# Order of the row phase and of two 1x1 chunks in a fused convolution, FFT and attention kernel

### What is the reference?

```python
# x: (16, 512, 64, 64) float32; MID = 256, HEADS = 8
xr = einsum('bchw,oc->bohw', x, reduce_w) + reduce_b            # 1x1, 512 -> 256
xr = depthwise_conv3x3(xr, dw_w) + dw_b                         # zero padding
xr = relu((xr - bn_mean) * bn_gamma / sqrt(bn_var + eps) + bn_beta)
fft_feat = fft2(xr, norm='ortho')
qkv = fft_feat.reshape(B, HEADS, 32, 4096)
qn = qkv / max(norm(qkv, axis=-1), 1e-12)
attn = softmax((einsum('bhcn,bhdn->bhcd', qn, qn) * temperature).real)
out = ifft2(einsum('bhcd,bhdn->bhcn', attn, qkv.real), norm='ortho').real
g = sigmoid(relu(mean(xr, (-2, -1)) @ gate_w1.T + gate_b1) @ gate_w2.T + gate_b2)
fwm = ifft2(fft_feat * fft2(g[:, :, None, None] * xr)).real
y = einsum('bchw,oc->bohw', concatenate([out, fwm], 1), post_w) + post_b + x
```

### Which lines change?

The row phase takes its eight groups in the order 4, 5, 6, 7, 0, 1, 2, 3, so that it begins with image rows 16 to 47 and row 0, and it begins when three quarters (`MIDDLE`) have their ReLU. The last six of the 64 tap operations are done by VectorE at the first three groups (3, 2, 1), and the last quarter's ReLU and squares by ScalarE within the row phase. The copies of wrapped rows and the first two even sums come ahead of the row phase (`middle_rows`), and the blocks of the even part are cut anew. `A` 0 moves from behind the sixth `D1` to behind `G` 6, and `A` 1 to behind `G` 7 and `CS`, so both lie between the last row transform and the first column transform. `D4` 1 comes directly behind `D4` 0. While the first image is loaded, 15 taps go between its chunks (`LEAD_TAPS`). The third load of the next x moves from group 3 to group 5 of the writes, and the fourth behind the first two column reads. The squares' unused output goes to another PSUM bank.

```diff
-CONV_PER_POST = [1, 3] + [1, 4] * 6 + [2, 0]
+CONV_PER_POST = [1, 2] + [1, 3] * 6 + [2, 1]
+ROW_TAPS = [3, 2, 1]
+LEAD_TAPS = {3: 3, 4: 3, 5: 3, 6: 3, 7: 3}
+MIDDLE = NCONV - 1
...
+def row_group(p):
+
+    return (p + NG // 2) % NG
...
-        if g == 6:
-            reduce_next(0)
     order += [("G", 5), ("D1", 7), ("G", 6)]
+    reduce_next(0)
+    order += [("G", 7), ("CS", 0)]
     reduce_next(1)
-    order += [("G", 7), ("CS", 0)]
...
-    order += [("E0", 0), ("D4", 0), ("E1", 0), ("P0", 0), ("P1", 0), ("D4", 1)]
+    order += [("E0", 0), ("D4", 0), ("D4", 1), ("E1", 0), ("P0", 0), ("P1", 0)]
...
-            q = blk % 3
-            return (blk // 3, 1024 * q, 1024) if q < 2 else (blk // 3, 2048, S)
+
+            first, n = ((17, 16), (1, 16), (0, 1))[blk // CT]
+            return blk % CT, S * first, S * n
...
-                    if g in (3, 7):
-                        next_x(2 if g == 3 else 3)
+                    if g == 5:
+                        next_x(2)
...
                 read_tiles(cols, columns, 1, cols_full)
+                next_x(3)
                 next_x(4)
...
                         if i == 0:
+                            pe.wait_ge(relu_done, MIDDLE * CT + NCONV * CT * b)
+                        if row_group(i) == NG - 1:
+                            pe.wait_ge(wrapped, 2 * (b + 1))
+                        if i == NG // 2:
                             pe.wait_ge(relu_done, NCONV * CT * (b + 1))
-                        if i == NG - 1:
-                            pe.wait_ge(wrapped, 2 * (b + 1))
                         k = begin(u)
                         for n in range(4):
...
-            for j in range(NCONV):
+            for j in range(MIDDLE):
...
-                        if i < E_BLOCKS:
-                            t, start, n = e_block(i)
-                            act.wait_ge(e_sum, 2 * (i + 1) + 2 * E_BLOCKS * b)
-                            nc.scalar.activation(eh[:, t, start:start + n], esum[:, i % 2, 0:n],
+                        for blk in {0: (0,), 1: (1,), 4: (2,), 5: (3,), 6: (4, 5)}.get(i, ()):
+                            t, start, n = e_block(blk)
+                            act.wait_ge(e_sum, 2 * (blk + 1) + 2 * E_BLOCKS * b)
+                            nc.scalar.activation(eh[:, t, start:start + n], esum[:, blk % 2, 0:n],
                                                  ACT.Copy).then_inc(e_high, 1)
-                        if i == 2 and not last:
+                        if i == 3 and not last:
                             next_full(0)
                             for half in range(2):
                                 split_high(0, half)
-                        if i == 6:
-                            act.wait_ge(small, small_at("tsq", b))
-                            nc.scalar.activation(nrm[:], tsq[:], ACT.Sqrt).then_inc(nrm_ready, 1)
...
+                        if i == 1:
+                            relu(MIDDLE, CONV_OPS * NCONV * b)
+                        if i in (2, 3):
+                            squares(MIDDLE, NCONV * CT * b, [i - 2])
+                        if i == 6:
+                            act.wait_ge(small, small_at("tsq", b))
+                            nc.scalar.activation(nrm[:], tsq[:], ACT.Sqrt).then_inc(nrm_ready, 1)
...
+            def middle_rows(b):
+
+                dve.wait_ge(relu_done, MIDDLE * CT + NCONV * CT * b)
+                nc.vector.tensor_copy(xr[:, :, S, :], xr[:, :, 0, :]).then_inc(wrapped, 1)
+                nc.vector.tensor_copy(xr[:, :, S + 1, :], xr[:, :, S // 2 - 1, :]).then_inc(wrapped, 1)
+                for blk in range(CT):
+                    even_sum(blk, b)
+
+            lead = 0
             for k in range(NCH):
                 for half in range(2):
                     split_low(k, half, 2 * k + half + 1)
-            for n in range(CONV_OPS * NCONV):
+                for _ in range(LEAD_TAPS.get(k, 0)):
+                    conv_step(lead, 0, 0, chunks=True)
+                    lead += 1
+            for n in range(lead, CONV_OPS * MIDDLE):
+                conv_step(n, 0, 0, chunks=True)
+            middle_rows(0)
+            for n in range(CONV_OPS * MIDDLE, CONV_OPS * NCONV - sum(ROW_TAPS)):
                 conv_step(n, 0, 0, chunks=True)
 
             def batch(b, last):
...
                     if kind == "T1":
-                        if i == 0:
+                        if i in (1, 2):
+                            even_low(i - 1)
+                        if i < len(ROW_TAPS):
+                            for _ in range(ROW_TAPS[i]):
+                                conv_step(row_tap[0], CONV_OPS * NCONV * b, CT * NCONV * b)
+                                row_tap[0] += 1
+                        if i == 3:
                             dve.wait_ge(relu_done, NCONV * CT * (b + 1))
-                            nc.vector.tensor_copy(xr[:, :, S, :], xr[:, :, 0, :]).then_inc(wrapped, 1)
-                            nc.vector.tensor_copy(xr[:, :, S + 1, :], xr[:, :, S // 2 - 1, :]).then_inc(wrapped, 1)
                             dve.wait_ge(wrapped, 2 * (b + 1))
-                            even_sum(0)
-                            even_sum(1)
-                        elif i <= E_BLOCKS:
-                            even_low(i - 1)
-                            if i + 1 < E_BLOCKS:
-                                dve.wait_ge(e_low, i + E_BLOCKS * b)
-                                even_sum(i + 1)
-                        if i == 2:
+                            even_sum(2, b)
+                            even_sum(3, b)
                             next_low(0)
-                        if i == 4:
+                        if i == 5:
+                            even_low(2)
+                            even_sum(4, b)
+                        if i == 6:
+                            even_low(3)
+                            even_sum(5, b)
+                        if i == 7:
+                            even_low(4)
+                            even_low(5)
+                        if i == 6:
                             dve.wait_ge(stats, 2 * NCONV * CT * (b + 1))
                             step(nc.vector.tensor_reduce(tot[:], sums[:], AX_X, ALU.add), "tot")
                             step(nc.vector.tensor_reduce(tsq[:], ssq[:], AX_X, ALU.add), "tsq")
+                    elif kind == "D1":
                         if i == 7:
...
                             p = 2 * i + half
                             for n in range(conv_before(p), conv_before(p + 1)):
                                 conv_step(n, conv_base, centre_base)
+                            if p == 2 * NCH - 2:
+                                middle_rows(b + 1)
```

More of the change, by code:

```diff
@@ L393, in write_rows @@
                 for h in range(2):
-                    sp.dma_start(scr1[2 * g + h].rearrange("s p c -> p s c"),
+                    sp.dma_start(scr1[2 * row_group(g) + h].rearrange("s p c -> p s c"),
                                  staged[S * h:S * (h + 1), g % NST].rearrange("p (s c) -> p s c", s=4)
@@ L659, in batch @@
                         if i == 0:
+                            pe.wait_ge(relu_done, MIDDLE * CT + NCONV * CT * b)
+                        if row_group(i) == NG - 1:
+                            pe.wait_ge(wrapped, 2 * (b + 1))
+                        if i == NG // 2:
                             pe.wait_ge(relu_done, NCONV * CT * (b + 1))
-                        if i == NG - 1:
-                            pe.wait_ge(wrapped, 2 * (b + 1))
                         k = begin(u)
                         for n in range(4):
-                            r = first_row(4 * i + n)
+                            r = first_row(4 * row_group(i) + n)
                             for t in range(CT):
@@ L675, in batch @@
                         mine = staged[:, i % NST].rearrange("p (s c) -> p s c", s=4)
-                        pairs = ((0, 1), (1, 0)) if i < NG - 1 else ((0, 1), (1, 0), (2, 2))
+                        pairs = ((0, 1), (1, 0)) if row_group(i) < NG - 1 else ((0, 1), (1, 0), (2, 2))
                         for t in range(CT):
@@ L682, in batch @@
                                                       half_sq[own, i % 2, C * m + P * t:C * m + P * (t + 1)],
-                                                      start=(i == 0 and t == 0 and s == 0), stop=(s == 2),
+                                                      start=(i == 0 and t == 0 and s == 0), stop=(i == NG - 1 and s == 1),
                                                       skip_group_check=True)
@@ L768, in squares @@
                         r = CONV_ROWS * j + 8 * half
-                        nc.scalar.activation(pgram[:].rearrange("p (h w) -> p h w", w=S), xr[:, t, r:r + 8, :],
+                        nc.scalar.activation(psmall[:].rearrange("p (h w) -> p h w", w=S), xr[:, t, r:r + 8, :],
                                              ACT.Square, accum_out=ssq[:, t, 2 * j + half:2 * j + half + 1]).then_inc(stats, 1)
@@ L852, in batch @@
```

(16 more changed lines are left out.)

### Where does the old version spend its time?

One profiled execution on the slowest core, in us unless ns is written; L12 is line 12 of the kernel. 1 busy time (PEld: TensorE's weight loads), 2 busy tenths in 40 slices (PEclk: granted clock), 3 DMA queues, 4 the chain that ended last, 5 costly groups with the idle time before them and its releaser, 6 DMA issues.

```text
span 3723.5 us, 45716 instructions
## 1 busy us (share of the span) xinstructions
PE 3196.8 (86%) x17184; PEld 2336.6 (63%) x17184; DVE 2706.3 (73%) x3305; ACT 2007.5 (54%) x3251; POOL 479.0 (13%) x264
## 2 busy tenths in 40 slices
PE   5498988989988899888888889899898998989979
PEld 4257576565766657566575665757666585665738
DVE  5779586796857868587785867968578685786833
ACT  4554745556465564655537455464655546556352
POOL 0002021020200202011020210202012030120302
PEclk9699998999999999999999999999999999999999
DMA  4255656565655655656556565665556565566566
GB/s 137 60 184 187 198 177 196 170 198 181 193 172 178 195 190 187 192 181 189 185 179 190 190 196 171 192 188 189 173 181 195 179 198 175 171 201 193 181 180 193
DMA packets 539355, 676.38 MB, mean 182 GB/s; under 512 B 46944, under 2 KB 440320, under 8 KB 539136
## 3 DMA queue, kind: packets, MB, share of 16 engines
q1 hardware_dynamic: 539136, 673.46, 57.6%
HBM read 404.90 MB, written 268.44 MB: 181 GB/s over the span
## 4 chain that ended last, share of the span: by engine, by line
DVE 49%; PE 28%; ACT 13%; issue 5%; DMA 5%; SPq 0%; DVEq 0%; POOL 0%; ACTq 0%
DVE xr L965 30%; PE pslot L520 18%; DVE xs L1131 6%; DVE fxl L1117 4%; DVE fxl L952 3%; DMA cols<-rows_to_columns 3%; ACT staged L851 2%; PE pslot L714 2%; ACT pix L831 2%; DVE Z L1064 2%; ACT fxh L737 2%; DVE Z L1066 2%; DMA rows_to_columns<-staged 2%; PE pslot L601 2%; ACT eh L835 1%
## 5 line engine op out<-in xcount | busy, mean ns | idle before, releaser
L965 DVE SCALAR_TENSOR_TENSOR xr<-padded,dw_sb,xr 128x1024 f32<-128x1024 f32 x1024 | 1408.8, 1429 | 1.5
L505 POOL TENSOR_TENSOR xs<-xs,turned 128x512 f32<-128x512 f32 (+1 forms) x256 | 477.8, 1869 | 3236.1 <-ACT turned L825 3186.4
L952 DVE TENSOR_TENSOR fxl<-xs,fxh 128x1024 fp32r<-128x1024 f32 x256 | 307.9, 1222 | 419.4 <-ACT fxh L737 419.2
L737 ACT ACTIVATE fxh<-xs 128x1024 fp32r<-128x1024 f32 x256 | 269.5, 1061 | 327.9 <-PE pslot L520 327.9
L520 PE MATMUL pslot<-eh,wah 128*128 128x256 f32 (+1 forms) x1152 | 344.6, 299 | 114.6 <-DVE xs L1131 65.1
L520 PE MATMUL pslot<-fxh,wrh 128*128 128x512 f32 x1024 | 422.8, 413 | 22.5 <-DVE fxl L952 22.5
L520 PE MATMUL pslot<-fxh,pwh 128*128 128x512 f32 x1024 | 415.9, 406 | 8.6 <-DVE fxl L1117 8.6
L1131 DVE SCALAR_TENSOR_TENSOR xs<-pslot,po_b,xs 128x512 f32<-128x512 f32 x512 | 358.5, 739 | 85.1 <-PE pslot L520 85.1
L824 ACT ACTIVATE turned<-pslot 128x504 f32<-128x504 f32 (+1 forms) x256 | 147.2, 575 | 502.6 <-PE pslot L520 502.6
L520 PE MATMUL pslot<-fxl,wrh 128*128 128x512 f32 x1024 | 410.4, 401 | 0.0
L520 PE MATMUL pslot<-fxh,wrl 128*128 128x512 f32 x1024 | 409.2, 400 | 0.0
(11 more groups left out here) (104 smaller groups left out, 5187.8 us busy)
## 6 DMA issues: line engine op xcount, KB each, us to landing
xs<-in_x SPq DMA_DIRECT2D x128, 1024.0 KB, 7.3
xs<-in_x SPq DMA_DIRECT2D x480, 256.0 KB, 4.0
out_y<-xs SPq DMA_DIRECT2D x480, 256.0 KB, 2.8
rows_to_columns<-staged SPq DMA_DIRECT2D x256, 256.0 KB, 3.4
cols<-rows_to_columns SPq DMA_DIRECT2D x128, 512.0 KB, 5.2
columns_to_rows<-staged SPq DMA_DIRECT2D x128, 512.0 KB, 3.3
pix<-columns_to_rows SPq DMA_DIRECT2D x128, 512.0 KB, 4.8
xs<-in_x SPq DMA_DIRECT2D x32, 192.0 KB, 4.8
```

Source lines behind the costliest of these rows:

```text
L505: nc.gpsimd.tensor_tensor(own, own, turned[:, half, :, 0:S * n], ALU.add).then_inc(even_in[half][i % 2], 1)
L737: nc.scalar.activation(fxh[:, tiles, :], xs[:, k % 2, tiles, :], ACT.Copy).then_inc(x_high, 1)
L952: nc.vector.tensor_tensor(fxl[:, tiles, :], xs[:, k % 2, tiles, :], fxh[:, tiles, :].bitcast(F32), ALU.subtract).then_inc(x_low, 1)
L965: nc.vector.scalar_tensor_tensor(out=conv_out(t, j), in0=conv_view(t, j, tap), scalar=dw_sb[:, t, tap:tap + 1], in1=conv_out(t, j), op0=AL ...
```

### How long did it take before?

| | |
|---|---|
| median of 3 runs | 3714.88 us (3713.33 to 3719.87) |
| the profiled execution | 3725.28 us |
| its span | 3723.5 us |
| TensorE matmul busy | 3196.8 us, 86% |
| VectorE busy | 2706.3 us, 73% |
| ScalarE busy | 2007.5 us, 54% |
| GpSimd busy | 479.0 us, 13% |
| mean DMA rate | 182 GB/s |
| chain that ended last | DVE 49%, PE 28%, ACT 13%, issue 5%, DMA 5% |

### What did the forecast say?

Successive limits: VectorE in output blocks, the last ReLU, ScalarE in the row phase, then exchange wait and low clock. 4 + 2 + 3 = 9 us, 8 counted over 15 handovers, plus 20: 3715 - 140 = 3575; predicted 3580 us, range 3525 to 3650.

### Did it help?

The edit saved 3.2% of the run time.

| | before | after |
|---|---|---|
| median | 3714.5 us (4 runs) | 3593.65 us (3589.57 to 3603.8, 4 runs) |
| ratio | | 0.9676, 95% interval 0.9656 to 0.9695 |
| profiled span | 3723.5 us | 3595.4 us |

The change made the kernel 121 us faster. In the two profiled executions the difference is 128 us, and the traces say when it arises. The first column transform of each image (`D2` 0) is a good mark. It starts at 191.5 us in the first image before and at 175.2 us after, and at 3580.6 and 3452.4 us in the last. So 16.3 us were won in the first image, (3580.6 - 191.5) - (3452.4 - 175.2) = 112 us in the 15 that follow, from 225.9 to 218.5 us per image, and nothing behind the last mark (142.9 and 143.0 us).

What follows compares the result with a forecast made beforehand.

Steps and rivals of the forecast that it cites:

- the prediction's 4 us for the clock: Behind the exchange gap: with both chunks there the clock holds over 12 us, 12 x (1 - 0.66) = 4 us per image.
- the six taps that leave them: Output blocks: each loses about 1.6 us of VectorE, TensorE then bounds, 4 of its 4.7 us idle time are won.
- the 7.1 us of the wait: TensorE's wait per image for the last ReLU ahead of the row phase, taken to go entirely.
- an estimated 5 us: Row phase: returns from the 7.1 us through six taps and the last ReLU stalling a full ScalarE; 2 us stay.
- Its own price for the six taps: Row phase: the six taps come back at 2.46 / 2 = 1.23 us each, with even halves between them.
- where 6 were counted: Output blocks and row phase, per image: the terms of 4 us for lighter blocks and 2 us left from the wait.
- 1 of overrun: Exchange gap: the two chunks overrun it by about 1 us, taken off the clock's 4 us, leaving 3.
- counted as about zero: Second inverse transform moved early: it only moves work between neighbours, about zero.
- some 20 us: First image: of its 74.5 us wait, 15 taps go to loading and 16 to the row phase, mostly returning; 20 stay.
- a margin of 1: Sum per image: 4 + 2 + 3 = 9 us, of which 8 were counted for 15 handovers, 120 us.
- The prediction's way to a slower kernel: Row phase: ScalarE waits for late taps, TensorE's clock falls; 10 us per image beyond the gain, about 3760 us; slower 0.04.

### Why the time was right and the account of it was not

**The main cause.** The two 1x1 chunks in the exchange gap and the second inverse transform behind the first are enough for nearly all of the gain: alone in the kernel before, they took it to 3616.43 us, 0.9723, of the 0.9676 that the whole change gives. The chunks alone gave 67 us (0.9818). About half of that is TensorE's clock: seven useless matmuls in the idle gap, and no other change, gave 31 us (0.9912). Most of the rest is the way from the first transpose to the first column transform, which the chunks shortened by 1.5 us per image because they now fill a wait. Beside the row phase's part the inverse transform is not needed: with it alone put back, the whole change took 3594.73 us.

**What the clock did.** Before the change TensorE idled 3.2 us for the first columns in the image looked at, and the 12 us that followed ran at a granted clock of 0.66, a mix of the full level of 2.4 GHz and the half level of 1.2 GHz. Column transform and chunk took 12.0 us; with the chunks in the gap they took 8.3 us at 1.00. By the Trainium skill, TensorE: Matmul & The Clock Gate, section HAM oscillation — how this bites in real kernels, a wait for DMA can put the clock down for the matmuls behind it, again at each tile. The traces agree: before the change the 16 images showed 0.65 to 0.89 in these 12 us, and with useless matmuls in the gap all of them showed 1.00. The mean before is 0.75, over the 13 images (the second to the fourteenth) that the means here are taken from. So the prediction's 4 us for the clock, 12 x (1 - 0.66), came from one of the lower images; by the mean it is 12 x (1 - 0.75) = 3.0 us, and the useless matmuls gave 2.8: TensorE's busy time from the first column transform to the next first transpose fell from 160.8 to 158.0 us, for the same matmuls.

**The output blocks.** The prediction let the six taps that leave them give 4 us per image. This nearly held. Beside the moved chunks and the early inverse transform, the stretch from the first column transform to the next first transpose fell from 174.9 to 164.3 us with the row phase's part. Of these 10.6 us, 7.1 are the wait for the ReLU that went, and 3.5 are left for the output blocks.

**The row phase.** Here the account failed. The prediction took the 7.1 us of the wait as won and let 5 us return, "an estimated 5 us", on the ground that the last ReLU stalls a full ScalarE. Its own price for the six taps, 1.23 us each, already made 7.4 us. All of the 10.6 us returned: the stretch from the first transpose to the first column transform grew from 44.2 to 54.8 us. Beside the other two parts, the row phase's part is worth 0.1 us per image (218.6 and 218.5), where 6 were counted. And ScalarE is not full: it is busy 31.2 of 40 us. It waits for VectorE, 4.2 us ahead of the last ReLU in the image looked at. VectorE's timeline in the changed kernel (start, duration, times, and in brackets the idle time before):

```profile
1650.07 1.40 DVE L1172 SCALAR_TENSOR_TENSOR xs<-pslot,po_b,xs 128x512 f32<-128x512 f32 x2
1651.39 2.47 DVE L980 SCALAR_TENSOR_TENSOR xr<-padded,dw_sb,xr 128x1024 f32<-128x1024 f32 x2
...
1654.05 1.20 DVE L992 TENSOR_TENSOR Z<-xr 128x1008 f32<-128x1008 f32 x1
...
1656.49 1.40 DVE L1172 SCALAR_TENSOR_TENSOR xs<-pslot,po_b,xs 128x512 f32<-128x512 f32 x2
1657.81 4.86 DVE L980 SCALAR_TENSOR_TENSOR xr<-padded,dw_sb,xr 128x1024 f32<-128x1024 f32 x4
1662.59 1.21 DVE L1038 TENSOR_TENSOR el<-Z,eh 128x1024 fp32r<-128x1024 f32 x1
...
1667.26 1.27 DVE L980 SCALAR_TENSOR_TENSOR xr<-padded,dw_sb,xr 128x1024 f32<-128x1024 f32 x1
1671.15 1.21 DVE L992 TENSOR_TENSOR Z<-xr 128x1008 f32<-128x1008 f32 x1 [2.62 <-ACT xr L768]
```

TensorE makes the first transpose at 1652.30 us, but VectorE still owes two output halves' share of taps, the even sums and six more taps, and runs through without a hole until 1668.5. The last ReLU ends at 1671.0, which is 18.7 us behind the first transpose. In the mean of 13 images, counted from the image's first column transform, this ReLU ends 183.9 us later, where it came after 174.6 us with the chunks and the inverse transform alone; the way from it to the next column transform shrank from 44.3 to 35.2 us. The start of TensorE moved; the ReLU on which the second half of the row phase waits came 9.3 us later, and that cancelled the start. About 5 us of this are VectorE's copies and first even sums (2.7 us, from 1653.78 to 1656.49) and two low halves of them (`el`, 1.2 us each), which came behind the last tap before and come ahead of it now.

The taps are not the only holder, though. With the six taps back between the output blocks the last tap was done 13.3 us before the ReLU ended, and still the row phase became only 2.2 us shorter (52.6), while the stretch ahead of it became 3.4 us longer (3619.1 us in all). The ReLU stands in ScalarE's order behind the first row transforms, and the first of these waits for the PSUM slot of the last output half, which VectorE empties late. With the even sums moved behind the last output half, in turn, that slot's wait more than halved, and the time stayed (3593.99 us), as the taps were still there. So two paths of nearly the same length lead to the ReLU, each through VectorE; each run shortened one, and no run shortened both.

The low clock in the row phase is the smaller part of the 10.6 us. From the first transpose to the first column transform TensorE's busy time, for the same matmuls, grew from 39.4 to 42.6 us, 3.2 us, and its idle time by 7.4. With the taps back between the blocks the busy time there was 39.8 us, and the stretch still took 8.4 us more than 44.2: the waits stay without the low clock.

**The exchange gap.** The prediction gave the chunks 3 us per image, 4 for the clock less 1 of overrun. The sum came near: 225.9 - 222.0 = 3.9 us alone, 222.1 - 218.5 = 3.6 us beside the rest. Its terms missed in opposite directions. Of the 3.9 us, the stretch behind the gap, where the clock counts, gave 180.9 - 178.6 = 2.3 in place of 4. And no overrun shows: the chunks alone shortened the way from the first transpose to the first column transform by 1.5 us, from 45.9 to 44.4, where the prediction had it 1 us longer.

**The second inverse transform.** It was counted as about zero. In the finished change that is what it measures (3594.73 us with it put back, 3593.65 with it). But with the row phase as before it is worth 222.0 - 218.6 = 3.4 us per image, because TensorE waited 3.2 us for its low half ahead of the first output products and then ran at a low clock: 0.83 in the mean of 13 images over 12 us, and 1.00 with the transform early. TensorE's busy time from the first column transform to the next first transpose fell from 158.2 to 155.9 us by it, so some 2.3 us of the gain are the clock, the same mechanism as in the exchange gap. In the finished change with the transform put back, the wait is 2.0 us and the clock there 0.98. The row phase's part relieves VectorE in the same place: on top of the chunks, without the early inverse transform, it brings 222.0 - 218.2 = 3.8 us per image. The two are substitutes. Either gives the 3.5 us or so, and both give it once.

**The first image.** The prediction left some 20 us; 16.3 were measured at the first column transform. With the chunks and the inverse transform alone it was 191.5 - 188.8 = 2.7 us, so the row phase's part, with its taps in the loading stage and the start at three quarters, gave 188.8 - 175.2 = 13.6 us. These two were not timed apart. It is nearly all that the row phase's part adds to the other two.

**The sum.** 9 us per image less a margin of 1 were predicted and 7.4 measured, so the time fell inside the range: the 6 counted for the row phase's part, where 0.1 is left beside the others, stand against the 3.4 of the inverse transform, counted as zero, and 0.9 more from the gap than the 3 counted. That these cancelled was luck, and the total hid a wrong account.

**Slower?** The prediction's way to a slower kernel, waits for late taps and a low clock in the row phase, did occur, at 5.6 us of wait for the ReLU and a clock of 0.79 in the 40 us looked at. They cost what the early start had given, and not 10 us beyond it.

### What carries over to other kernels?

An early start of one engine is worth little while the work that the next stage waits for last is on another engine: follow that engine from the release to the last thing it owes, and count from there. If taking one holder away changes little, look for a second path of the same length. An idle gap of TensorE costs more than its length if the granted clock behind it is low, so independent matmuls belong into the gap, and useless ones there show quickly what the clock is worth. Take the price of the clock from the mean over all images and not from one. Parts that relieve the same wait do not add, so take away each part and also run each alone before naming what carried the gain.

### What did the runs show of the hardware?

The low clock behind a short idle time could last longer than the idle time. In the image at 1774 us TensorE was busy all the time, and yet the mean clock of the 12 us was 0.67, so about 12 x 0.33 x 2 = 8 us of them were at the half level, behind 3.2 us of idle time. By the mean of 0.75 over 13 images it was about 12 x 0.25 x 2 = 6 us. Both are estimates from the granted clock:

```profile
1774.12:1786.10 11.98, 11.98 (x42) 8.32 (x44) 3.00 (x5) 4.27 (x6) 0.00 (x0) 0.67 0.41 145
```

Taps have two prices. In the row phase, where GpSimd does nothing, four took 4.86 us, 1.2 us each; between output blocks, while GpSimd makes its additions (1.7 to 2.0 us each, two per block), three took 5.7 us, 1.9 us each. In the changed kernel, VectorE and then GpSimd by their timelines:

```profile
1602.38 5.72 DVE L980 SCALAR_TENSOR_TENSOR xr<-padded,dw_sb,xr 128x1024 f32<-128x1024 f32 x3
...
1657.81 4.86 DVE L980 SCALAR_TENSOR_TENSOR xr<-padded,dw_sb,xr 128x1024 f32<-128x1024 f32 x4
```

```profile
1603.07 1.71 POOL L514 TENSOR_TENSOR xs<-xs,turned 128x512 f32<-128x512 f32 x1 [6.86 <-ACT turned L836]
1605.06 1.96 POOL L514 TENSOR_TENSOR xs<-xs,turned 128x512 f32<-128x512 f32 x1 [0.28 <-ACT turned L836]
```

By the Trainium skill, SBUF — State Buffer, section Who interferes with whom, "A DVE instruction with two SBUF inputs contends with a GpSimd instruction that reads SBUF". The rows fit it, 1.9 against 1.2 us for a tap; no run here took GpSimd's additions away.
